# The last batch but one's branch product, moved from the matrix loop to the ending

**Profile.** How to read it: one execution, slowest core, us unless ns; L and a number is a source line. 1 busy time by engine, 2 the same in 40 slices (tenths; PEclk the granted TensorE clock), 3 DMA queues, 4 the chain that set the end, 5 groups by cost and what they waited for, 6 DMA issues and landing times.

```text
span 1737.7 us, 24520 instructions
## 1 busy us (share of the span) xinstructions
PE 1706.0 (98%) x7766; PEld 1369.6 (79%) x7766; DVE 1450.6 (83%) x6011; ACT 697.3 (40%) x1125; POOL 80.8 (5%) x118
## 2 busy tenths in 40 slices
PE   9999999999999999999999999999999999999788
PEld 7888788887888888887888878888888878888643
DVE  4322499988998889997999889988899979998887
ACT  4333534344344443335342453444334354424441
POOL 0000000010000100000000100001000000001000
PEclk9999999999999999999999999999999999999889
DMA  6323433374235822556334752349324563337803
GB/s 235 97 86 124 142 98 109 110 226 169 91 110 139 272 99 89 130 182 207 98 109 109 222 179 94 102 126 267 117 96 122 168 222 108 110 98 213 199 1 97
DMA packets 68465, 241.92 MB, mean 139 GB/s; under 512 B 8176, under 2 KB 8304, under 8 KB 67696
## 3 DMA queue, kind: packets, MB, share of 16 engines
q1 hardware_dynamic: 51024, 179.54, 32.0%
q0 software_dynamic: 16128, 58.73, 13.5%
q10 hardware_dynamic: 1184, 2.10, 0.4%
HBM read 202.58 MB, written 33.55 MB: 136 GB/s over the span
## 4 chain that ended last, share of the span: by engine, by line
PE 89%; DVE 6%; DMA 3%; ACT 1%; issue 1%; SPq 0%; ACTq 0%; DVEq 0%
PE acc L1019 72%; PE y_ps L1076 4%; DMA piece<-xn 3%; PE turn_ps L1034 3%; DVE piece L886 3%; PE logit_ps L1042 2%; PE logit_ps L1045 2%; DVE w_lo L643 1%; PE y_ps L1108 1%; DVE x_lo L651 1%; PE acc L1076 1%; PE y_ps L1066 1%; PE acc L1129 1%; PE acc L1131 1%; PE acc L1151 1%
## 5 line engine op out<-in xcount | busy, mean ns | idle before, releaser
L1019 PE MATMUL acc<-w_hi,x_hi 128*128 128x512 f32 x2048 | 811.1, 396 | 2.1 <-DVE w_lo L643 2.1
L1019 PE MATMUL acc<-w_hi,x_lo 128*128 128x512 f32 x2048 | 799.1, 390 | 0.0
L1019 PE MATMUL acc<-w_lo,x_hi 128*128 128x512 f32 x2048 | 797.5, 389 | 0.0
L409 ACT ACTIVATE w_hi<-w_raw 128x1024 fp32r<-128x1024 f32 x256 | 270.4, 1059 | 449.4 <-DMA w_raw<-wt 449.2
L1019 PEld LDWEIGHTS acc<-w_hi,x_lo 128*128 128x128 f32 x2048 | 384.3, 188 | 82.8
L1019 PEld LDWEIGHTS acc<-w_hi,x_hi 128*128 128x128 f32 x2048 | 384.7, 188 | 81.7 <-DVE w_lo L643 2.3
L1019 PEld LDWEIGHTS acc<-w_lo,x_hi 128*128 128x128 f32 x2048 | 385.1, 188 | 77.0
L643 DVE TENSOR_TENSOR w_lo<-w_raw,w_hi 128x1024 fp32r<-128x1024 f32 x256 | 311.6, 1217 | 113.8 <-ACT w_hi L409 113.1
L886 DVE SCALAR_TENSOR_TENSOR piece<-cond,kern,piece 128x512 f32<-128x512 f32 x448 | 304.6, 744 | 9.1 <-DMA piece<-xn 9.1
L827 DVE RECIPROCAL vec<-vec 128x8 f32<-128x8 f32 x1536 | 239.7, 197 | 0.1
L825 DVE TENSOR_REDUCE vec<-work 128x8 f32<-128x32 f32 x1536 | 237.4, 193 | 0.2
(11 more groups left out here) (125 smaller groups left out, 787.5 us busy)
## 6 DMA issues: line engine op xcount, KB each, us to landing
w_raw<-wt SPq DMA_DIRECT2D x256, 512.0 KB, 3.6
x_raw<-xt SPq DMA_DIRECT2D x64, 512.0 KB, 5.6
piece<-xn POOLq DMA_DIRECT2D x56, 512.0 KB, 7.0
out<-piece POOLq DMA_DIRECT2D x56, 512.0 KB, 4.7
x_raw<-xn SPq DMA_DIRECT2D x32, 128.0 KB, 5.0
grouped<-cond SPq DMA_DIRECT2D x16, 256.0 KB, 8.0
out<-x_raw SPq DMA_DIRECT2D x6, 256.0 KB, 3.6
out<-x_raw ACTq DMA_DIRECT2D x6, 256.0 KB, 4.1
```

Of the source, the lines that this page charges most:

```text
L409: nc.scalar.activation(w_hi[:, unit % HI_SLOTS, :, :], w_raw[:, unit % LO_SLOTS, :, :], ACT.Copy).then_inc(w_hi_ready, 1)
L1019: mm = nc.tensor.matmul(acc[t][:], stationary, moving, start=(chunk == 0 and m == 0), stop=(chunk == CHUNKS - 1 and m == 2))
```

**Starting point.**

| what | value |
|---|---|
| median of 3 runs | 1739.31 us |
| the profiled execution, its own time | 1739.69 us |
| its span | 1737.7 us |
| TensorE busy, share of the span | 1706.0 us, 98% |
| VectorE busy | 1450.6 us, 83% |
| ScalarE busy | 697.3 us, 40% |
| chain that ended last: TensorE, VectorE, DMA | 89%, 6%, 3% |
| granted TensorE clock, mean | 0.994 |

**Task.**

```python
w = weight[adapter_ids]                             # one of 8 adapters for each of 8 batches
h = einsum('bsi,boi->bso', x, w)                    # 8 x 512 tokens, 2048 -> 2048
h_norm = h * rsqrt(mean(h * h) + eps)
H_res = sinkhorn(h_norm @ W_res.T + base)           # 4x4 for each token, 50 iterations
H_pre, H_post = softmax(h_norm @ W_pre.T + ..), softmax(h_norm @ W_post.T + ..)
H_res = (1 - g) * I + g * H_res
x_streams = h.reshape(B, T, 4, 512)
x_pre = einsum('btnc,btn->btc', x_streams, H_pre)
y = x_pre @ W_branch                                # the branch product, 512 x 512
out = x + einsum('btij,btjc->btic', H_res, x_streams) + einsum('btc,btn->btnc', y, H_post)
```

**Change tried.** The branch product of batch 6 (`LATE`) leaves the loop of batch 7. Its `x_pre` is kept for all four tiles, and its last softmax weights are kept in `late_post`. The residual of batch 6 is loaded into the output pieces without adding, so the stored output of batch 6 lacks `y`. In the ending TensorE turns the kept `x_pre` and multiplies it, interleaved with the product of the last batch; ScalarE scales the result and GpSimd adds it to the stored output by accumulating transfers. Moreover: the ending has 2 filler products for 9, the first unit of all is loaded and split in halves, 32 warm-up transposes stand for 40, and the last batch's residual and output are laid out on the host so that each transfer is contiguous for a partition.

```diff
-WARM_UP = 40
-WARM_END = 9
+WARM_UP = 32
+WARM_END = 2
 PRE_AT = (8, 13, 17, 21)
+PRE_AT_LAST = (8, 17, 25, 29)
-MIX_AT_LAST = {21: 1, ..., 28: 3, 29: 4, 30: 4, 31: 1}
+MIX_AT_LAST = {21: 2, ..., 28: 3, 29: 2, 30: 3, 31: 3}
...
-        xpre = sb("xpre", [P, C])
+        xpre = sb("xpre", [P, TILES, C])
...
 # GpSimd
+                if c == LATE:
+                    pool.wait_ge(stored[slot], place // OUT_SLOTS * 16)
+                    nc.gpsimd.dma_start(piece[:, slot, :, :], residual
+                                        ).then_inc(residual_in[slot], 16)
+                    return
+            def add_late(q):
+                place, slot = LATE * MIX_PAIRS + q, q % LATE_SLOTS
+                pool.wait_ge(late_spread, (q + 1) * 2)
+                pool.wait_ge(stored[q % OUT_SLOTS], (place // OUT_SLOTS + 1) * 16)
+                nc.gpsimd.dma_start(out[bass.ds(place, 1), :, :]
+                                    .rearrange("a p (s c) -> (a p) s c", s=2),
+                                    late_out[:, slot, :, :], accum_op=ALU.add
+                                    ).then_inc(late_added[slot], 16)
...
 # ScalarE, ending
                 answer_rms(asks, dones)
-                copy_logits(b)
+                copy_logits(b, end_logit)
+                late_high(0)
+                late_low(0)
                 answer_softmaxes(asks)
                 answer_log_step(asks, 0)
                 weigh_streams(0)
-                for t in range(TILES):
-                    if t + 1 < TILES:
-                        weigh_streams(t + 1)
-                    split_pre(t)
+                for t in range(TILES - 1):
+                    late_high(t + 1)
+                    pre_high(t)
...
                     if t > 0:
                         copy_y(t - 1)
+                    late_low(t + 1)
+                    pre_low(t)
+                    weigh_streams(t + 1)
+                    spread_late(t)
+                answer_log_step(asks, 1)
+                pre_high(TILES - 1)
+                copy_y(TILES - 2)
+                pre_low(TILES - 1)
+                spread_late(TILES - 1)
+                spread_post(0)
                 copy_y(TILES - 1)
-                answer_log_step(asks, 1)
-                for t in range(TILES):
+                for t in range(1, TILES):
                     spread_post(t)
...
 # TensorE, first unit of batch 0: all high products of both halves, then w_lo, then x_lo
+            def first_unit():
+                for m in range(3):
+                    for k in range(UNIT_CHUNKS):
...
 # TensorE, ending
-                gather(BATCHES)
-                pe.wait_ge(acc_free, BATCHES * STREAMS * TILES)
+                turn_late(0)
+                gather(BATCHES, end_logit)
+                take_late(0)
+                branch_late(0)
+                turn_late(1)
                 turn_terms(0)
                 for t in range(TILES):
                     if t + 1 < TILES:
+                        take_late(t + 1)
+                    take_pre(t)
+                    if t + 2 < TILES:
+                        turn_late(t + 2)
+                    if t + 1 < TILES:
+                        branch_late(t + 1)
+                    branch_last(t)
+                    if t + 1 < TILES:
                         turn_terms(t + 1)
-                    take_pre(t)
-                    branch(BATCHES - 1, t, acc[t])
...
 # TensorE, loop of the last batch
-                        if end and half and U == PRE_T_AT[t]:
+                        if end and b < BATCHES - 1 and half and U == PRE_T_AT[t]:
                             turn_pre(b - 1, t)
-                        if end and half and U == Y_AT[t]:
+                        if end and b < BATCHES - 1 and half and U == Y_AT[t]:
                             branch(b - 1, t, y_ps[t % 2])
```

More of the change, by code:

```diff
@@ L50 @@
 TAU = 0.1
+LATE = BATCHES - 2
+LATE_SLOTS = 3
 BLOCKS = 2
@@ L165, in build @@
         same_stream = sb("same_stream", [P, STREAMS])
-        spread_kern = sb("spread_kern", [P, GROUPS, TILES * STREAMS, STREAMS])
-        own_kern = sb("own_kern", [P, GROUPS, TILES * STREAMS])
+        late_bytes, end_bytes = LATE_SLOTS * 2 * C * 4, C * 4
+        late_out = nc.alloc_sbuf_tensor_at("late_out", [P, LATE_SLOTS, 2, C], F32,
+                                           offset=w_hi_place)
+        end_logit = nc.alloc_sbuf_tensor_at("end_logit", [2 * NLOGIT, C], F32,
+                                            offset=w_hi_place + late_bytes)
+        end_kern = w_hi_place + late_bytes + end_bytes
+        spread_kern = nc.alloc_sbuf_tensor_at("spread_kern", [
+            P, GROUPS, TILES * STREAMS, STREAMS], F32, offset=end_kern)
+        own_kern = nc.alloc_sbuf_tensor_at("own_kern", [P, GROUPS, TILES * STREAMS], F32,
+                                           offset=end_kern + GROUPS * TILES * NRES * 4)
+        assert end_kern + GROUPS * TILES * (NRES + STREAMS) * 4 <= (
+            w_hi_place + HI_SLOTS * UNIT_CHUNKS * C * 4)
         minus_ident = sb("minus_ident", [P, P], F32R)
@@ L217, in build @@
         out_ready = sem("out_ready")
+        late_turned, late_hi_ready = sem("late_turned"), sem("late_hi_ready")
+        late_taken, late_lo_ready = sem("late_taken"), sem("late_lo_ready")
+        late_post_ready = sem("late_post_ready")
+        late_y_ready, late_spread = sem("late_y_ready"), sem("late_spread")
+        late_added = [sem(f"late_added{i}") for i in range(LATE_SLOTS)]
         step = sem("step")
@@ L244, in x_units @@
             return units + [(b + 1, u) for u in X_AT.get(U, ()) if b < BATCHES - 1]
[L246 to L262, removed]
         def batches(eng, body, ending):
@@ L301, in load_last_residual @@
                 wait_unit(sp, BATCHES - 1, 3 * PASS_UNITS + q)
[L302 to L308, removed]
+                sp.dma_start(end_out[:, 2 * q:2 * q + 2, :], xn[(BATCHES - 1) * MIX_PAIRS + q, :, :]
+                             .rearrange("p (e c) -> p e c", e=2)).then_inc(x_in[q], 16)
             def group_cond(j):
@@ L317, in group_cond, with store_planes @@
                                  ).then_inc(cond_grouped, 16)
+            def store_planes(n, number):
+                q, e = divmod(n, 2)
+                sp.wait_ge(out_ready, n + number)
+                sp.dma_start(out[(BATCHES - 1) * MIX_PAIRS + q, :, e * C:(e + number) * C]
+                             .rearrange("p (e c) -> p e c", e=number),
+                             end_out[:, n:n + number, :]).then_inc(stored_last, 16)
             def ending():
@@ L323, in ending @@
                     group_cond(j)
-                store_ending(sp, (0, 1))
+                for q in range(MIX_PAIRS - 1):
+                    store_planes(2 * q, 2)
+                for e in range(2):
+                    store_planes(END_PLANES - 2 + e, 1)
             def rows(t, place):
@@ L330, in body @@
                 last = isinstance(b, int) and b == BATCHES - 1
-                adapter = adapter_of(b)
                 if not end:
-                    for u in range(PASS_UNITS):
+                    for k in range(UNIT_CHUNKS):
+                        sp.dma_start(x_raw[:, k, :], xt[0, :, k * TOKENS:(k + 1) * TOKENS]
+                                     ).then_inc((x_first_in, x_in[0])[k], 16)
+                    adapter = adapter_of(b)
+                    for k in range(UNIT_CHUNKS):
+                        sp.dma_start(w_raw[:, 0, k, :],
+                                     wt[bass.ds(index(adapter * UNITS), 1), :,
+                                        k * C:(k + 1) * C].rearrange("a p c -> (a p) c")
+                                     ).then_inc((w_first_in, w_in[0])[k], 16)
+                    for u in range(1, PASS_UNITS):
                         load_x(b, u)
@@ L336, in body @@
                             load_weights(adapter, b, u)
-                        if u == 0:
-                            sp.dma_start(base_sb[:], base.to_broadcast([P, NLOGIT + 1])
-                                         ).then_inc(base_in, 16)
+                    sp.dma_start(base_sb[:], base.to_broadcast([P, NLOGIT + 1])
+                                 ).then_inc(base_in, 16)
                     sp.dma_start(wall_raw, wall).then_inc(wall_in, 16)
@@ L360, in _ @@
                 sp.wait_ge(stored[slot], (BATCHES - 1) * 2 * 16)
-            sp.wait_ge(stored_last, (TILES + 1) * STREAMS * 16)
+            for slot in range(LATE_SLOTS):
+                sp.wait_ge(late_added[slot], len(range(slot, MIX_PAIRS, LATE_SLOTS)) * 16)
+            sp.wait_ge(stored_last, (MIX_PAIRS + 1) * 16)
         @block.gpsimd
@@ L397, in _ @@
             store(BATCHES - 2, MIX_PAIRS - 1)
+            for q in range(MIX_PAIRS):
+                add_late(q)
         @block.scalar
@@ L417, in x_high, with first_high @@
                                      ).then_inc(x_hi_ready, 1)
+            def first_high():
+                for k in range(UNIT_CHUNKS):
```

(147 more changed lines are left out.)

40 lines of the change are left out of this document (23 added, 17 removed).

**Predicted.** TensorE was taken to pace the last loop, VectorE close behind, and VectorE's chain to bound the ending: 1739.3 - 10 (loop) - 2 (ending) - 1.5 (start) = 1725.8 us; predicted 1726 us, range 1718 to 1736.

**After the run.** New time over old: 0.9886, so faster.

| what | before | after |
|---|---|---|
| median | 1738.96 us (4 runs) | 1719.69 us (4 runs) |
| ratio, 95% interval | | 0.9886 (0.9872 to 0.9900) |
| the profiled execution, its own time | 1739.69 us | 1719.40 us |
| its span | 1737.7 us | 1717.6 us |
| granted TensorE clock, mean | 0.994 | 0.999 |

The kernel is 19.3 us faster by the medians and 20.1 us by the two spans. The forecast was 1726 us, range 1718 to 1736.

A forecast was written before the change was run, and what follows sets the result against it.

The forecast's parts named there:

- three gains that the forecast added up: Matrix loop of the last batch 10 us, ending 2 us, start 1.5 us, taken from 1739.3 us.
- the loop: Last batch's matrix loop: 48 branch products and 16 transposes leave, at most 13.9 us; 10 counted, VectorE's slack nearly used up.
- the ending: After the last loop: nearly all added work hidden, 2 us shorter with larger contiguous stores, bounded by VectorE's chain.
- the start: First unit's load: halves let TensorE's first real product start about 2 us sooner; 1.5 us counted, as later loads follow hard.
- The base sums begin about 5 us later: Ending: sixteen base sums start about 5 us later relative to the loop's end, idle time taking part of the added product.
- The added work: Ending: 48 branch products come back with 16 turns in float32, about 19 us of TensorE.
- The sums take 30 us, as before: Ending: the sixteen base sums took 30 us before the change, followed by 7.72 us of filler products.
- Seven fillers fewer save 6.0 us: Ending, before the matrix is spread: seven of nine fillers go, 7 x 0.86 = 6.0 us; VectorE's chain allows at most 4.61.
- VectorE held up by 8 us behind ScalarE's doubled copies: Ending, slower case: ScalarE's doubled copies delay VectorE's chain 8 us, loop gains only 4 us: 1743 us; slower 0.10.

**Why the prediction was right in its direction and too small.**

The direction, the mechanism and the range held: 1719.7 us measured, 1726 forecast, 1718 to 1736 as the range, so the time lies close to its lower end. **The main cause is the move itself**: with only the other edits (halved first unit, fewer warm-up turns and fillers, contiguous last loads and stores) the kernel took 1735.4 us, and the move on top of them brought 15.7 us more, of 19.3 in all. In the last loop 48 branch products and 16 turns are gone, TensorE still waits for nothing there, and the stretch from the gathering of logits (TensorE adds up those of the batch before, early in the loop) to the loop's last product fell from 182.3 to 169.6 us; with only the other edits it stayed at 182.3. In the ending the same products cost nothing: with 44 of the 48 late matmuls left out the kernel took 1720.5 us, no less than with all. The move needs its new order on ScalarE for this: with ScalarE's answer to VectorE put back behind the last tile the kernel took 1732.5 us, and only some 3 to 4 of the 15.7 us were left. Of the three gains that the forecast added up, by the two profiled executions, the loop was put 2.7 us too low, the ending 4.8 too low and the start 0.9 too high.

- *The loop gives 10 of at most 13.9 us, because VectorE is nearly full.* Too low: it gave 12.7, and between 12.6 and 12.7 in four other runs with the move. VectorE did become 98% busy over 165 us of the loop, but the split weights still came in time and TensorE waited for nothing. 90-odd per cent busy on the engine beside the pacing one was read as a loss, and it was none. The bound was a little high, as a turn is shorter than the mean instruction: 48 x 0.227 us of starting distance are 10.9, which leaves 1.8 us for 16 turns.
- *The base sums begin about 5 us later, relative to the loop's end.* 2.9 us. The added product ran in gaps in which TensorE had waited for ScalarE: 6.69 us before the first forming of `x_pre` and 5.14 before the sums, of which 1.59 and 0.99 are left. The added work was put at about 19 us of TensorE; the chain's rows make it some 16, four times 0.89 us of turns and 2.75 of products, and four subtractions of under 0.5.
- *The sums take 30 us, as before.* 27.6. Before, TensorE idled before them and the granted clock was 0.55 over their first 5.4 us; with the added product it was 1.00. This is the other half of why the ending hides the product: with 44 matmuls left out the clock fell to 0.54 at the first forming of `x_pre`, which took 6.69 us for 3.84.
- *Seven fillers fewer save 6.0 us, bounded by VectorE's chain, of which at most the 4.61 us of its wait can be won.* The bound was the mis-sized step. It took VectorE's chain as fixed, but it became 2.6 us shorter: ScalarE now answers the second log step of the Sinkhorn iterations before the last tile's work, and VectorE waits 0.8 us for 3.4. So VectorE has its spread matrix back 5.5 us sooner, counted from the loop's last product: 2.6 from this, 2.9 from its wait for TensorE (1.75 for 4.61). With the answer put back behind the last tile VectorE waited 10.8 us. Without the move the fillers were worth 3.0 us, as TensorE then waited 2.84 us for VectorE's matrix; with it they were worth the whole 6.0, and nine fillers put back cost 4.9.
- *Ending with the larger stores: 2 us shorter.* From the loop's last product to the end it was 6.8 us shorter in the two profiled executions: sums begun 2.9 later and done 2.4 faster, fillers 6.0, mixing 1.7 slower, the end after the last add 3.0 shorter. Besides the wait above, the stores were under-sized: from the start of the last add to the end it is 3.45 us for 6.47. With strided stores put back it is 6.7 again; that kernel was 3.5 us slower in the median, with intervals that overlap. Against it stand 1.7 us of mixing at a lower clock, which the forecast did not have.
- *The start gives 1.5 us.* The first product starts 2.9 us sooner (7.29 for 10.15), but the first product of the second unit, after a wait of 0.7 us for its split weights, only 1.4 sooner (14.28 for 15.73), and at the gathering of logits of the last loop 0.6 us is left. The five other kernels with the halved first unit were there between 1437.0 and 1440.4 us, for 1438.7 before, so a gain at the start is not clear of chance.
- *VectorE held up by 8 us behind ScalarE's doubled copies*, the way to a slower kernel, is what the run with the answer behind the last tile shows at 10.8 us; the change avoids it by its order.

**What to carry to other kernels.**

In this kernel work moved for nothing from a loop that one engine paces into a tail in which that engine waited for others, once the queue that it passes through in the tail was reordered so that the tail's own chain is answered first; without that order 12 us of the gain were lost. In such a move, look whether the filled gaps also keep the clock up, and whether a chain named as the bound itself gets shorter. Side edits of the same change (fillers, the last store's shape) are worth measuring apart: here they made 3.7 us alone, and the seven fillers were worth 3.0 us alone and 6.0 once the chain beside them was shorter.

**What the runs showed of the hardware.**

- Less work for TensorE in the ending did not make it finish earlier. With 44 of 48 late matmuls left out, the granted clock was 0.54 from 1625.4 to 1632 us, after TensorE had waited 4.10 us there; that is close to the lower of the clock's two levels, 1.2 and 2.4 GHz. With the whole product it was 1.00. The Trainium skill, "TensorE: Matmul & The Clock Gate", section "What's actually happening", says that "the default state is throttled, and activity releases the throttle"; these rows agree.
- The mixing ran at either speed after the same wait. In the kernel after, and in the same kernel with strided stores put back, which leaves TensorE's work as it is, TensorE waited 1.85 and 1.84 us before its first mixing product; in the first the granted clock then was 0.55 over 3.6 us and the last add came 15.77 us later, in the second it came 14.08 us later. Nine fillers ahead of it, 7.7 us of work, went with the fast form before the change and with the slow form in the kernel after. What decides between the two is open; it is worth 1.7 us.
- Contiguous last stores of 256 KB landed in 2.4 us (median), strided ones of 128 KB each, four to a part over two queues, in 3.4 and 4.2 us.
